# One score mask in four added by VectorE, first packs on two queues, six graphs in the first group

## The diff under test

In each step the second unit's mask is no longer added by matmuls: VectorE adds a transposed mask (`maskT`) to the bank, and ScalarE waits for that. So that this always falls on the second unit, the order of key tiles is turned from head to head, and key tiles 3 and 7 are the ones it meets; their masks are turned by TensorE once for each half, as products of the ring. The first pass writes its sums over its own PSUM bank and no longer into `dump`. The packs of the first graph are loaded by two queues, in two halves of four heads, and GpSimd does two of its four splits. The first group has six graphs, and sends, weights, routing and results are placed anew. Cut:

```diff
-SPLIT = 5
+SPLIT = 6
...
+TURNED = (3, 7)
+BY_VECTOR = 1
 NEG_AT = 55
 LEAD = (52, 54, 58, 60, 62, 63)
-ROUTE_A = 2 * SPLIT + 2
-
-SENDS = ((), range(0, 4)), (range(4, 8), range(8, 12)), (range(12, 16), range(16, 20))
+ROUTE_A = 2 * SPLIT + 1
+
+SENDS = (range(0, 0), range(0, 9)), (range(9, 10), range(10, 19)), (range(19, 20), range(20, 24))
...
+def score_tile(u):
+
+    step, place = u // HPG, u % HPG
+    g, s = step // TPB, step % TPB
+    j = (s + place - BY_VECTOR) % HPG
+    keys = [kt for kt in range(TPB) if kt not in TURNED]
+    for i, kt in enumerate(TURNED):
+        keys.insert(i * HPG + j, kt)
+    kt = keys[s]
+    return g * HPG + j, kt, TURNED.index(kt) if kt in TURNED else None
...
-        if u == 42:
+        if u == 48:
             yield "norm", c
-        if u == 47:
+        if u == 53:
             yield "logit", c
+    if n + 1 < HALVES and u in (49, 51):
+        yield "mask", 2 * (n + 1) + (u == 51)
...
-        for graph in range(2):
-            for a in range(2):
-                yield "xT", 2 * graph + a
-            for a in range(CHUNKS if graph == 0 else 2):
-                yield "chunk", CHUNKS * graph + a
-            if graph == 0:
-                for a in range(2):
-                    yield "V", a
-    if unit == 7:
-        yield "chunk", CHUNKS + 2
-    if unit == 15:
-        yield "chunk", CHUNKS + 3
+        for a in range(2):
+            yield "xT", a
+        for a in range(CHUNKS):
+            yield "chunk", a
+        for a in range(2):
+            yield "V", a
+    if unit in (1, 3):
+        yield "xT", 2 + (unit == 3)
+    if unit in (5, 7, 11, 15):
+        yield "chunk", CHUNKS + (5, 7, 11, 15).index(unit)
     if unit in (19, 23):
         yield "V", 2 + (unit == 23)
+    if unit in (27, 29):
+        yield "mask", (unit == 29)
...
+        def load_first(eng, w):
+
+            eng.wait_ge(parts_stored[w], 16 * (CHUNKS // 2))
+            pack, blocks = (qpack, kpack)[w], (Q_BLOCKS, K_BLOCKS)[w]
+            for g, arrived in enumerate((packs_begun, packs_loaded)):
+                own = slice(g * HPG, (g + 1) * HPG)
+                for i in range(len(blocks)):
+
+                    j = i ^ w
+                    eng.dma_start(pack[j * HD:(j + 1) * HD, 0, own, :],
+                                  t.parts_dram[0, w, blocks[j]].rearrange("(h d) n -> d h n", d=HD)[:, own, :])\
+                        .then_inc(arrived, 16)
...
-            load_packs(0)
+            load_first(sp, 0)
...
-                at = n - (slots[0] + XRING + 18)
-                if at >= 0 and at % 3 == 0 and at // 3 < OWN:
-                    load_results(at // 3)
-                if at >= 7 and (at - 7) % 3 == 0 and (at - 7) // 3 < OWN:
+                at = n - (slots[0] + XRING + 12)
+                if at >= 0 and at % 2 == 0 and at // 2 < OWN:
+                    load_results(at // 2)
+                if at >= 9 and at % 2 == 1 and (at - 9) // 2 < OWN:
...
+            for c in range(1, CHUNKS, 2):
+                split(pool, c)
...
-                step, j = u // HPG, u % HPG
-                h, kt = step // TPB * HPG + j, step % TPB
+                h, kt, by_vector = score_tile(u)
                 if u == 0:
                     pe.wait_ge(s1_free, order.first_through("neg", n))
                     pe.wait_ge(mask_done, QPH * (n + 1))
                 out = bank("score", n, u)
-                nc.tensor.matmul(out, kpack[0:AROWS, b2, h, kt * P:(kt + 1) * P],
-                                 qpack[0:AROWS, b2, h, hf * HALF:(hf + 1) * HALF], start=True, stop=False,
-                                 skip_group_check=True)
-                for qt in range(QPH):
+                last = nc.tensor.matmul(out, kpack[0:AROWS, b2, h, kt * P:(kt + 1) * P],
+                                        qpack[0:AROWS, b2, h, hf * HALF:(hf + 1) * HALF], start=True,
+                                        stop=by_vector is not None, skip_group_check=True)
+                for qt in range(QPH if by_vector is None else 0):
                     last = nc.tensor.matmul(out[:, qt * P:(qt + 1) * P], mask[:, mask_slot(n), qt, kt * P:(kt + 1) * P],
                                             t.identb[:, :], start=False, stop=(qt == QPH - 1), skip_group_check=True)
                 last.then_inc(ring_done, 1)
...
-                if i == 0 and n % 2 == 0:
+                if n == 0 and i == 0:
+                    pe.wait_ge(packs_begun, 16 * LOADS)
+                if n % 2 == 0 and i == (HPG if n == 0 else 0):
                     pe.wait_ge(packs_loaded, 16 * LOADS * (n // 2 + 1))
...
+            def turn_mask(a):
+                n, i = a // 2, a % 2
+                out = bank("mask", a)
+                pe.wait_ge(mask_done, QPH * (n + 1))
+                for qt in range(QPH):
+                    last = nc.tensor.matmul(out[:, qt * P:(qt + 1) * P],
+                                            mask[:, mask_slot(n), qt, TURNED[i] * P:(TURNED[i] + 1) * P], t.identb[:, :],
                                             start=True, stop=True)
                 last.then_inc(ring_done, 1)
...
+                if score_tile(u)[2] is not None:
+
+                    act.wait_ge(mask_added, STEPS * n + u // HPG + 1)
...
-                if k >= 2:
-
-                    dve.wait_ge(s1_free, k - 1)
                 t.alone(dve)
-                nc.vector.tensor_tensor_reduce(out=dump[:, k % 2, :], in0=s1_ps[:, k % S1_SLOTS, :],
+                nc.vector.tensor_tensor_reduce(out=s1_ps[:, k % S1_SLOTS, :], in0=s1_ps[:, k % S1_SLOTS, :],
                                                in1=mask[:, mask_slot(n), qt, :], scale=1.0, scalar=-3e38,
                                                op0=ALU.add, op1=ALU.max, accum_out=rowmax[:, n % 2, qt, h:h + 1])\
                     .then_inc(s1_free, 1)
+
+            def add_mask(n, u):
+
+                h, kt, i = score_tile(u)
+                k = order.ring["score", n, u]
+                if u == BY_VECTOR:
+                    dve.wait_ge(drained, order.through("mask", 2 * n + 1))
+                dve.wait_ge(ring_done, k + 1)
+                here = st_ps[:, k % BANKS, :]
+                nc.vector.tensor_tensor(here, here, maskT[:, n % 2, i, :], ALU.add).then_inc(mask_added, 1)
...
+                    if u % HPG == BY_VECTOR:
+                        add_mask(n, u)
...
-                        elif u == 30:
+                        elif u == 35:
                             statistics(n - 1)
-                        elif u == 32:
+                        elif u == 38:
```

More of the change, by code:

```diff
@@ L87, in ring_after @@
     if n == ROUTE_A:
[L88 to L91, removed]
+        if u in (17, 19):
+            yield "count", (u == 19)
+        if u in (21, 23):
+            yield "rank", (u == 23)
 def ring_before(unit):
     if unit == -1:
-        for graph in range(2):
-            for a in range(2):
-                yield "xT", 2 * graph + a
-            for a in range(CHUNKS if graph == 0 else 2):
-                yield "chunk", CHUNKS * graph + a
-            if graph == 0:
-                for a in range(2):
-                    yield "V", a
-    if unit == 7:
-        yield "chunk", CHUNKS + 2
-    if unit == 15:
-        yield "chunk", CHUNKS + 3
+        for a in range(2):
[8 more added lines that the diff above has]
+        yield "chunk", CHUNKS + (5, 7, 11, 15).index(unit)
     if unit in (19, 23):
         yield "V", 2 + (unit == 23)
+    if unit in (27, 29):
+        yield "mask", (unit == 29)
 def ring_beside(i):
@@ L233, in __init__ @@
         self.upto_flat = cut(1, m)
[L234 to L238, removed]
+        self.offset, self.offset_flat = self.count, self.count_flat
+        self.rank = cut(2, m).rearrange("p (t e) -> p t e", e=E)
+        self.scan_ones = cut(3, m)
+        self.chosen = [area[:, 4 * m + j * m // 2:4 * m + (j + 1) * m // 2].bitcast(BF16).rearrange("p (t e) -> p t e", e=E)
                        for j in range(2)]
-        self.either_flat = area[:, 6 * m:6 * m + m // 2].bitcast(BF16)
+        self.either_flat = area[:, 5 * m:5 * m + m // 2].bitcast(BF16)
         self.either = self.either_flat.rearrange("p (t e) -> p t e", e=E)
@@ L292, in layer @@
             .rearrange("p (r j t d) -> p r j t d", r=2 * groups[1].graphs, j=2, t=QPH)
-        dump = sb("dump", [P, 2, N], BF16)
+        maskT = sb("maskT", [P, 2, len(TURNED), HALF], BF16)
         rowmax = sb("rowmax", [P, 2, QPH, H])
@@ L347, in layer @@
         adj_loaded = [sem(f"adj_loaded{r}") for r in range(ADJ_RING)]
-        packs_loaded, mask_done = sem("packs_loaded"), sem("mask_done")
+        packs_begun, packs_loaded, mask_done = sem("packs_begun"), sem("packs_loaded"), sem("mask_done")
         s1_done, s1_free, neg_step = sem("s1_done"), sem("s1_free"), sem("neg_step")
-        ring_done, drained = sem("ring_done"), sem("drained")
+        ring_done, drained, mask_added = sem("ring_done"), sem("drained"), sem("mask_added")
```

(97 more changed lines are left out.)

## The computation

```python
h, d = (NUM_HEADS, HEAD_DIM)
q = (node_features @ Wq).reshape(b, n, h, d).transpose(0, 2, 1, 3)
...
scores = jnp.einsum('bhqd,bhkd->bhqk', q, k) / jnp.sqrt(jnp.float32(d))
mask = adjacency_matrix[:, None, :, :] > 0
scores = jnp.where(mask, scores, jnp.float32(-1000000000.0))
w = jax.nn.softmax(scores, axis=-1)
ctx = jnp.einsum('bhqk,bhkd->bhqd', w, v)
...
logits = jnp.einsum('bsd,de->bse', x, gate_w) + gate_b
probs = jax.nn.softmax(logits, axis=-1)
top_probs, top_idx = jax.lax.top_k(probs, 2)
...
hidden = jax.nn.silu(h1) * h2
expert_out = jnp.einsum('bseh,eho->bseo', hidden, w3)
```

## The kernel as it stood

| what | value |
|---|---|
| median of 3 runs | 1537.15 us (1530.29 to 1538.3) |
| the profiled execution's own time | 1541.53 us |
| its span in the profile | 1539.8 us |
| TensorE (PE) busy | 1391.0 us, 90% |
| VectorE (DVE) busy | 932.1 us, 61% |
| ScalarE (ACT) busy | 843.5 us, 55% |
| GpSimd (POOL) busy | 779.9 us, 51% |
| mean granted TensorE clock | 0.952 |
| 640 to 880 us: PE, DVE, ACT busy | 235.66, 166.68, 147.65 of 240 us |
| first 90 us: PE busy | 36.55 us |
| last 120 us: PE busy | 78.50 us |

### One profiled run, no edit

One profiled execution on the slowest core, in us unless ns is written; L12 is line 12 of the kernel. 1 busy time (PEld: TensorE's weight loads), 2 busy tenths in 40 slices (PEclk: granted clock), 3 DMA queues, 4 the chain that ended last, 5 costly groups with the idle time before them and its releaser, 6 DMA issues.

```text
span 1539.8 us, 30020 instructions
## 1 busy us (share of the span) xinstructions
PE 1391.0 (90%) x10472; PEld 763.2 (50%) x10472; DVE 932.1 (61%) x2260; ACT 843.5 (55%) x1712; POOL 779.9 (51%) x694
## 2 busy tenths in 40 slices
PE   3369999999999999999999999999798899989873
PEld 2024555455555545554555555445454566656552
DVE  5287857776676667667665867796520355434443
ACT  5005666566566656665665666566465465545331
POOL 5341571375337236543733553344677467777742
PEclk8569999999999999999999999999999899999997
DMA  4889117112711621180153118005242433323544
GB/s 137 147 289 231 56 66 96 59 57 67 118 36 56 92 74 56 49 136 35 50 90 83 42 63 118 28 28 191 81 117 68 128 97 83 92 79 87 171 142 134
DMA packets 132835, 147.49 MB, mean 96 GB/s; under 512 B 13202, under 2 KB 99873, under 8 KB 132688
## 3 DMA queue, kind: packets, MB, share of 16 engines
q1 hardware_dynamic: 123472, 128.63, 35.4%
q0 software_dynamic: 9216, 16.94, 3.3%
HBM read 96.98 MB, written 50.63 MB: 96 GB/s over the span
## 4 chain that ended last, share of the span: by engine, by line
PE 68%; DMA 10%; POOL 8%; issue 6%; DVE 4%; SPq 3%; ACT 2%; POOLq 0%; DVEq 0%; ACTq 0%
PE st_ps L778 13%; PE pv_ps L796 13%; PE st_ps L782 12%; PE s_ps L809 12%; PE s_ps L970 6%; DMA adj_in<-in_adj_dram 5%; PE st_ps L987 3%; DMA ytok_dram<-room 3%; POOL xs_dram L666 2%; POOL room L624 2%; DVE dump L1151 2%; PE st_ps L874 2%; PE s_ps L978 1%; DMA room<-ytok_dram 1%; POOL ytok_dram L728 1%
## 5 line engine op out<-in xcount | busy, mean ns | idle before, releaser
L1151 DVE CUSTOM_DVE_ANT_0 dump<-s_ps,room 128x1024 bf16<-128x1024 f32 x512 | 621.6, 1223 | 302.2 <-PE s_ps L809 223.8
L1024 ACT ACTIVATE hold<-st_ps 128x512 f32<-128x512 f32 x1024 | 579.2, 597 | 357.7 <-PE st_ps L782 357.7
L624 POOL TENSOR_SCALAR room<-adj_in 128x1024 bf16<-128x1024 int32 x64 | 232.3, 3630 | 450.7 <-issue 245.1
L782 PEld LDWEIGHTS st_ps<-identb,room 128*128 128x128 bf16 x4096 | 319.2, 98 | 176.9 <-issue 14.4
L782 PE MATMUL st_ps<-identb,room 128*128 128x128 bf16 x4096 | 400.4, 220 | 0.0
L778 PE MATMUL st_ps<-room 120*128 120x512 bf16 x1024 | 396.1, 387 | 2.5 <-issue 2.5
L809 PE MATMUL s_ps<-room 96*128 96x512 bf16 x1024 | 319.3, 395 | 55.8 <-DVE rowmax L1151 31.4
L796 PE MATMUL pv_ps<-hold 128*32 128x512 f32 x2048 | 276.1, 606 | 0.0
L778 PEld LDWEIGHTS st_ps<-room 120*128 120x128 bf16 x1024 | 99.5, 97 | 265.8 <-ACT hold L1024 189.0
L728 POOL DMA_INDIRECT ytok_dram<-room x160 | 157.2, 982 | 90.9 <-issue 40.1
L970 PE MATMUL s_ps<-room 128*128 x320 | 178.5, 640 | 3.9 <-DVE room L1391 1.6
(11 more groups left out here) (142 smaller groups left out, 1150.7 us busy)
## 6 DMA issues: line engine op xcount, KB each, us to landing
adj_in<-in_adj_dram SPq DMA_DIRECT2D x64, 512.0 KB, 3.6
room<-parts_dram SPq DMA_DIRECT2D x96, 256.0 KB, 14.8
parts_dram<-area SPq DMA_DIRECT2D x32, 384.0 KB, 2.6
hold<-xs_dram SPq DMA_DIRECT2D x160, 65.0 KB, 1.8
room<-ytok_dram SPq DMA_DIRECT2D x32, 256.0 KB, 3.3
xs_dram<-wide SPq DMA_DIRECT2D x1, 6240.0 KB, 19.2
adj_in<-xn_dram SPq DMA_DIRECT2D x40, 128.0 KB
xs_dram<-wide SPq DMA_DIRECT2D x1, 4160.0 KB, 30.2
```

The source lines that it names most:

```text
L624: nc.gpsimd.tensor_scalar(mask[:, mask_slot(n), q, :], adj_in[:, tile % ADJ_RING, :], 0.0, MASKED, ALU.is_le, ALU.mult).then_inc(mask_done, 1)
L782: last = nc.tensor.matmul(out[:, qt * P:(qt + 1) * P], mask[:, mask_slot(n), qt, kt * P:(kt + 1) * P], t.identb[:, :], start=False, stop=( ...
L1024: nc.scalar.activation(probs[:, u % P_RING, :], src, ACT.Exp, scale=SCALE).then_inc(drained, 1)
L1151: nc.vector.tensor_tensor_reduce(out=dump[:, k % 2, :], in0=s1_ps[:, k % S1_SLOTS, :], in1=mask[:, mask_slot(n), qt, :], scale=1.0, scalar ...
```

## Timing with the edit

The edit cost 3.4% of the run time.

The changed kernel took 1585.01 us (median of 4 runs, 1584.08 to 1585.49), the kernel before 1533.72 us beside it: ratio 1.0335, 95% interval 1.0294 to 1.0376. The profiled span went from 1539.8 to 1583.8 us. The execution of the kernel before that was profiled took 1541.53 us, 7.8 us above that median, so the spans differ by 44.0 us and the medians by 51.3 us; in which stretch this scatter lies is not known.

The account below looks back on a forecast made before the run. The prediction took a loop through TensorE, VectorE and ScalarE to replace TensorE as the bound in plain steps; 1537 + 60 - 20 = 1577 us, less some 7 us, gave 1570 us, range 1485 to 1620.

Parts of the forecast that it names:

- Where TensorE is the bound: Middle of the program: without a quarter of the mask matmuls, about 50 us less if TensorE were still the bound; not expected.
- a loop through three engines: Plain steps: score unit, first-pass product, VectorE's maximum, addition, exponential; 3.6 to 4.0 us with handovers, so no gain.
- Where another product takes a bank behind the masked unit: Three to six steps of a half: the wait comes a unit earlier, about 1 us lost each, 60 us over fifteen halves.
- 60 less 7: Middle: 60 us lost behind masked units, less some 7 us kept by steps whose other product stands ahead of them.
- The two ends: Start and finish: first packs on two queues and a smaller last group give back about 20 us, a guess.
- the sum: Whole kernel: 1537 + 60 - 20 = 1577 us, with some 7 us taken off for steps that gain.
- The strongest way to the other side: Middle: loop hides under TensorE's work, most of the 50 us stays, about 1480 us with the ends; chance of faster 0.38.

## Looking back

### Why the prediction was right, and where its sizes were off

The main cause of the slowdown is an order: in each step VectorE adds the mask behind the step's first row maximum, and TensorE's next step waits for the bank that this addition holds up. With the addition issued ahead of that maximum, and nothing else altered, the changed kernel took 1537.4 us and not 1585.0 us; with all masks back on TensorE and every other part of the change kept it took 1519.2 us. So the mask part costs 65.8 us, and turning the order alone takes 47.7 us of that away. With the order as it was and other stages' products moved ahead of the vector-masked unit it took 1559.2 us, and with both edits 1533.1 us: the order costs in part where such products stand, so the two gains do not add up. The rest, 14 to 18 us, has several candidates that no run separates.

- **Where TensorE is the bound, taking 0.23 us a step from it should give about 50 us; the prediction did not expect it, since a loop through three engines closes.** Right. It put the loop at 3.62 us and, with handovers, at 3.6 to 4.0 us, against 3.74 us for the step. Four or five plain steps in a row of an even half became 3.86 us long, and the waits are those of the loop: TensorE's score products waited 93.7 us for exponentials, the exponentials 380.6 us for additions. Two plain steps of a half elsewhere did gain their 0.23 us. The addition was put at 0.69 us from another instruction of 512 elements and took 0.724 us on average. The Trainium skill, "VectorE: DVE Perf Modes", section "The TRN2 errata — SBUF-src ops pay a fixed extra latency per instruction", gives 691 ns for an fp32 addition of 512 elements, for operands in SBUF; this one, in place in PSUM, agrees within 5%.
- **Where another product takes a bank behind the masked unit, about 1 us is lost, 4 us a half, 60 us over fifteen.** Right in size. Against the kernel with all masks on TensorE, even halves grew by about 3.1 us (65.3 to 68.4 us), odd ones, which also carry the query and key products of a coming graph, by 5.0 us (69.1 to 74.1 us), and all of the middle but the half with the routing by 53 us, where the prediction had 60 less 7. With these products moved ahead of the masked unit and nothing else altered, the kernel took 1559.2 us, 25.9 us less, though one of them then waited for GpSimd. Not every long step has such a product: one that has it ahead of the masked unit takes 4.87 us, and 4.18 us with the masks on TensorE.
- **The two ends give back about 20 us.** Too large: the head (up to the first values product) became 11.9 us shorter, the tail (behind the last) 2.1 us longer, 9.8 us together. Which of the edits at the head brought the 11.9 us was not tried. TensorE's first pass began at 49.2 us and not at 63.5 us, after 27.9 us in one wait for packs (before, 23.2 us), and stood 3.6 us more for the rest of them. The Trainium skill, "Trainium Kernel Development and Optimization", section "Key Constraints", says that DMA queues of several engines share the same 16 DMA engines and save only issue time; the runs here, with the DMA engines 81% busy in that stretch, fit it and do not test it.
- **Not in the sum: the routing.** The half that routes six graphs took 89.4 us; with the masks on TensorE the same routing left it at 73.8 us, so 15.6 us of the mask part lie here. VectorE is busy 74.83 of its 89.39 us, and each routing piece ahead of an addition holds up the ring: an exponential there waited 3.57 us for an addition, and TensorE 2.18 us for the exponential:

```profile
1035.56 1.58 DVE L1336 TENSOR_TENSOR area<-iota_e,top_index 128x768 bf16<-128x768 f32 x1
...
1038.51 0.73 DVE L1222 TENSOR_TENSOR st_ps<-st_ps,maskT 128x512 f32<-128x512 f32 x1
...
1039.34 2.06 ACT L1077 ACTIVATE hold<-st_ps 128x512 f32<-128x512 f32 x4 [3.57 <-DVE st_ps L1222]
...
1039.99 0.39 PE L812 MATMUL st_ps<-room 120*128 120x512 bf16 x1 [2.18 <-ACT hold L1077]
```

- **Nor in the sum: a stop that the new placing takes away.** Before, VectorE waited for GpSimd ahead of the second norm's statistics (5.25 us in one half), and one step was 5.9 to 8.5 us long in each even half from half 2 to half 12, and 13.9 us in half 14; in the changed kernel, which issues the statistics later, these steps are plain ones. Which of its new places did that was not tried. With the masks on TensorE the middle is 14.8 us shorter than before, this wait among what it gained. The two omissions have opposite signs, so 1570 us came within 15 us of 1585 us partly by luck, by their cancelling.
- **The strongest way to the other side, that the loop hides under TensorE's work and the time is 1480 us.** It did not happen, and no run with the loop opened came near it. With the addition first, plain steps reach 3.51 us, but other stretches give that back: the last steps of a half, where a copy of 2.30 us and three maxima meet the addition (three steps of 12.9 us together, 12.4 us in the change's own order, 12.1 us with the masks on TensorE), the routing half (81.0 us against 73.8 us), and a step of each odd half in which a copy waits 3.25 us for GpSimd. With the other products moved as well the kernel took 1533.1 us, as much as before (ratio 1.0010, 0.9990 to 1.0030), and not the 1490 to 1515 us expected of it; there TensorE waited up to 2.5 us in each odd half for tokens that GpSimd normalises. That VectorE is too full for the additions is shown for the routing half and the end of a half; whether GpSimd's work and the places of the products decide the rest stays open.

### What to carry to other kernels

When work moves from the bound engine to one with idle time, do not weigh busy times but lay out the ring: from the buffer's producer through every engine in their program order until the buffer is free, with all that the new worker does ahead of the moved piece. If that turn is longer than the bound engine's step, the saving is lost, and the first thing to try is the order on the worker: a single swap was worth 47.7 of 65.8 us here. Then look at the stretches in which the worker is fullest (the routing here), since a mean of 69% busy says nothing of them, at those where a turned order is the worse one (the end of a half), and at what a third engine must have ready by then: once TensorE's steps were shorter, they met GpSimd's work.

### What the runs showed of the hardware

The row maximum writes its sums over its PSUM bank now instead of into a bf16 tile: 1231 ns on average against 1223 ns, practically the same; reading its accumulator takes 139 ns and not 83 ns. Two maxima in a row start 1.19 us apart (707.30 and 708.49 us in the run with the addition first and the other products moved). Before the change it was 1.32 us at one place (700.20 and 701.52 us) and 1.15 us at another (695.67 and 696.82 us), so neither the new place of the sums nor the wait that the change drops between them shows a gain.

In the routing half the granted clock was 0.90, against 1.00 in the halves ahead of it: TensorE's level fell from 2.4 to 1.2 GHz for a part of it. Ahead of that part it had waited 3.06 us for an exponential, and the eight values products that follow took 1.93 us, not 1.06 us. With the addition first and the same routing it was 0.98.
